# The y half of the negative hats on GpSimd, with GpSimd's program of the stage written out

## The chip, the cores and the metric

One core of one Trainium2 chip. The time is the device time of one execution in microseconds (us); of several runs the median is given. The engines are TensorE (PE; its weight loads are PEld), VectorE (DVE), ScalarE (ACT), GpSimd (POOL) and SyncE (SP). Each works through its own list of instructions in order; they meet at semaphores.

## The reference

Two blocks of a metaformer over an input of 16 images with 64 channels of 16 x 16 pixels: linear attention, a dense mixture of experts, a deformable convolution, and a second mixture of experts with two experts per token. The change lies in the deformable convolution:

```python
    out = _conv2d(x, offset_w, offset_b)              # 3x3, 27 channels out
    o1, o2, mask_raw = jnp.split(out, 3, axis=1)
    offset = jnp.concatenate([o1, o2], axis=1)
    mask = jax.nn.sigmoid(mask_raw)
...
    py = base_y.astype(x.dtype) + off[:, 0]
    px = base_x.astype(x.dtype) + off[:, 1]
    sampled = _bilinear_sample(x, py, px) * mask[None]
    return jnp.einsum('ckhw,ock->ohw', sampled, w.reshape(w.shape[0], C, K2))
```

Bilinear sampling of a tap at (py, px) is a sum over rows and columns, weighted with two hat functions: max(0, 1 - |py - s|) for the row s and the same with px for the column s. With 16 rows and 16 columns each tap has 16 y weights and 16 x weights; the sigmoid mask is multiplied into the x weights.

## The kernel before

Images go in pairs: PAIRS = 8, one image of a pair in each half of the partitions. Channels of the offset convolution are laid out as NCH = 36 coordinates per pixel (18 y coordinates, then 18 x coordinates, for 2 images and 9 taps), with the 18 mask channels behind them. HALF = 2 is the number of 128-pixel halves of an image.

For every pair p the hats stage does this (u = p % 2 chooses a buffer):

- GpSimd, `window(p)` (L343): copies a padded image pair into XW[u]. It waits until the offsets of pair p-2 are done (semaphore p_off).
- TensorE, `offsets(p)` (L648, L650): the 3x3 convolution from XW[u] into PSUM, after the window copy (g_xw).
- ScalarE, `offsets(p)` (L1035): copies that result to SBUF.
- TensorE, `to_pixel_rows(p)` (L663): brings it to pixels on partitions, in PSUM.
- VectorE, `distances(p)` (L1403): dist = coordinate - s for 16 values of s, 128 x 1152.
- ScalarE, `masks(p)` (L1042): the sigmoid.
- VectorE, `negative_hats(p)`: clears the sign of dist (L1410), then writes nhat = |dist| - 1. The y half is a tensor_scalar (L1412), the x half a scalar_tensor_tensor that also multiplies with the mask (L1414). Each half raises v_hat by one.
- ScalarE, `first_part(p)` (L1046): HT's fp16 first part, relu(-nhat), after both halves.
- VectorE, `second_part(p)` (L1420): the fp16 rest, min(nhat, 0) + first part. It raises v_lo.
- TensorE, `hats(p)` (L673): 18 transposes of HT into three PSUM banks; ScalarE, `hats(p)` (L1053): three copies out of them into HAT.

dist, nhat and mask have one buffer each. The order on each engine is fixed by the program: VectorE does distances(p+1), second_part(p), negative_hats(p+1). ScalarE does first_part(p), masks(p+1), offsets(p+2), hats(p-1). TensorE does to_pixel_rows(p+2), offsets(p+3), hats(p). A `Chain` makes VectorE wait for its own instruction: `hc` counts v_hc to 2p+1 after distances(p) and to 2p+2 after the sign clearing of pair p. GpSimd made the window and the leading part of pairs 0 and 1 ahead of the stage, then loops over the other windows, clears GB (L363) after the last offsets, and later casts the leading parts of pairs 2 to 7 (L350).

The weights (`taps`) follow the stage: TensorE spreads the hats of HAT over channels, VectorE multiplies y by x weights (L1443), TensorE gathers (L790).

Of the kernel before, what the change touches and what calls it, by code (L numbers as in the profile page):

```python
# [18 lines left out]
ALU = mybir.AluOpType  # L19
# [10 lines left out]
PAIRS = B // 2  # L30
# [11 lines left out]
NCH = 4 * K2  # L42
# [68 lines left out]
def metaformer(nc, x_in, packs, sel16_in, out):  # L111
    ctx = ExitStack()
    with ctx:
        def sb(name, shape, dt=F32):
            return ctx.enter_context(nc.sbuf_tensor(name, shape, dt))

        def sem(name):
            return ctx.enter_context(nc.semaphore(name))
# [14 lines left out]
        def w(name, i=None, k=None):  # L133
            return cols[name] if i is None else cols[name][:, i * k:(i + 1) * k]
# [82 lines left out]
        dist = sb("dist", [P, HALF, NCH, 16])  # L217
        nhat = sb("nhat", [P, HALF, NCH, 16])
# [12 lines left out]
        def bank(b):  # L231
            return PS[:, b, :]
# [20 lines left out]
        v_f, v_fc, v_lg, a_lg, p_f, a_gr = (sem(n) for n in ("v_f", "v_fc", "v_lg", "a_lg", "p_f", "a_gr"))  # L253
        p_w1, a_h1, p_w2, v_h2, p_wo, v_xf = (sem(n) for n in ("p_w1", "a_h1", "p_w2", "v_h2", "p_wo", "v_xf"))

        p_off, a_off, p_offT, a_mask, v_hat, a_hi, v_lo, p_hT, a_hat, v_hc = (sem(n) for n in
            ("p_off", "a_off", "p_offT", "a_mask", "v_hat", "a_hi", "v_lo", "p_hT", "a_hat", "v_hc"))
        g_xw, g_xh, v_xl, p_ik, a_ik, p_rx, p_rep, a_hx, v_M, p_S, v_xd = (sem(n) for n in
            ("g_xw", "g_xh", "v_xl", "p_ik", "a_ik", "p_rx", "p_rep", "a_hx", "v_M", "p_S", "v_xd"))

# [10 lines left out]
        def pair(t, p):  # L271
            return t[:, bass.ds(p * NPX, NPX)]
# [4 lines left out]
        def none_yet(p):  # L277
            return isinstance(p, int) and p == 0

        def bc(ap, axis, n):  # L280

            ap = ap.unsqueeze(axis)
            shape = list(ap.shape)
            shape[axis] = n
            return ap.broadcast_to(shape)
# [6 lines left out]
        def inner(rows, p):  # L292

            return XP[rows, bass.ds(p, 1), 1:1 + HH, 1:1 + WW].squeeze(1)
# [4 lines left out]
        @block.sync  # L299
        def _(sp):  # L300
            sp.dma_start(W[0][:, :], packs[0]).then_inc(s_w[0], 16)
            for q in range(QUADS):
                sp.dma_start(X_p[:, 2 * q:2 * q + 2, :], x_v[:, 2 * q:2 * q + 2, :]).then_inc(s_x[q], 16)
            for n in range(1, len(PACKS)):
                sp.dma_start(W[n][:, :], packs[n]).then_inc(s_w[n], 16)
            sp.dma_start(s16[:, :], sel16_in).then_inc(s_sel, 16)

            for q in range(QUADS):
                sp.wait_ge(v_xm, q + 1)
                sp.dma_start(out_v[:, 2 * q:2 * q + 2, :], X_p[:, 2 * q:2 * q + 2, :]).then_inc(s_out, 16)  # L310
            sp.wait_ge(s_out, 16 * QUADS)


        @block.gpsimd
        def _(pool):
            nc.gpsimd.memset(XP[:, :, :, :], 0.0).then_inc(g_pad, 1)
            nc.gpsimd.memset(gate0[:, :, :], 0.0).then_inc(g_pad, 1)


            def copy_pair(p, u):  # L320
                pool.wait_ge(v_xn, QUADS)
                if not (isinstance(p, int) and p < 2):
                    pool.wait_ge(p_qv, p * 2 - 2)
                nc.gpsimd.tensor_copy(XS[:, u, :], pair(XN, p)).then_inc(g_xs, 1)

            for u in range(2):
                copy_pair(u, u)
            with pool.Fori(1, PAIRS // 2) as b:
                p = b * 2
                for u in range(2):  # L330
                    copy_pair(p + u, u)


            pool.wait_ge(s_w[3], 16)
            nc.gpsimd.tensor_copy(wdp[:, 0, :], w("wd")).then_inc(g_wh, 1)
            pool.wait_ge(g_wh, 1)
            nc.gpsimd.tensor_tensor(wdp[:, 1, :], w("wd"), wdp[:, 0, :].bitcast(F32), ALU.subtract).then_inc(g_wp, 1)


            def window(p, u):  # L340
                if not (isinstance(p, int) and p < 2):
                    pool.wait_ge(p_off, p - 1)
                nc.gpsimd.tensor_copy(XW[:, u, :, :], XP[:, bass.ds(p, 1), :, :].squeeze(1)).then_inc(g_xw, 1)  # L343


            def leading_part(p, u):
                if not (isinstance(p, int) and p < 2):
                    pool.wait_ge(p_ik, (p - 1) * UNITS + 1)
                for i in range(2):
                    nc.gpsimd.tensor_copy(XC[:, u, i, :].rearrange("r (h w) -> r h w", h=HH), inner(slice(P), p))\  # L350
                        .then_inc(g_xh, 1)

            pool.wait_ge(v_xn, 2 * QUADS + 1)
            for u in range(2):
                window(u, u)
            for u in range(2):
                leading_part(u, u)
            with pool.Fori(1, PAIRS // 2) as b:
                pool.wait_ge(v_xn, b + 2 * QUADS + 1)
                for u in range(2):  # L360
                    window(b * 2 + u, u)
            pool.wait_ge(p_off, PAIRS)
            nc.gpsimd.memset(GB[:, :, :], 0.0).then_inc(g_pad, 1)  # L363
            with pool.Fori(1, PAIRS // 2) as b:
                for u in range(2):
                    leading_part(b * 2 + u, u)
# [531 lines left out]
        def _(act):  # L898
# [66 lines left out]
            with act.Fori(0, PAIRS // 2 - 1) as b:  # L965
                for u in range(2):
                    p = b * 2 + u
# [69 lines left out]
            def masks(p, u):  # L1037
                act.wait_ge(v_hc, 2 * p + 1)
                if not none_yet(p):
                    act.wait_ge(v_hat, 2 * p)  # L1040
                rows = bank(ROW_BANKS[u])[:, 0:HALF * C].rearrange("r (j n) -> r j n", j=HALF)
                fn(mask[:, :, :], rows[:, :, NCH:NCH + NCH // 2], ACT.Sigmoid).then_inc(a_mask, 1)  # L1042

            def first_part(p, u):
                act.wait_ge(v_hat, 2 * p + 2)
                fn(HT[:, u, :, :, 0, :], nhat[:, :, :, :].rearrange("r j (g c) s -> r (j g) c s", c=4), ACT.Relu,  # L1046
                   scale=-1.0).then_inc(a_hi, 1)

# [17 lines left out]
            def ahead(p, u):  # L1066
                first_part(p, u)
                if none_yet(p):
                    first_projected(range(4, UNITS))
                if not (isinstance(p, int) and p + 1 >= PAIRS):  # L1070
                    masks(p + 1, 1 - u)
                if not (isinstance(p, int) and p + 2 >= PAIRS):
                    offsets(p + 2, u)
                if not none_yet(p):
                    hats(p - 1)
# [8 lines left out]
            deviation_of(QUADS - 1)  # L1084
            load_table(SIGMOID)
            masks(0, 0)
            offsets(1, 1)
            first_projected(range(2, 4))
# [72 lines left out]
        def _(dve):  # L1161
            tt, ts, stt, red = (nc.vector.tensor_tensor, nc.vector.tensor_scalar, nc.vector.scalar_tensor_tensor,
                                nc.vector.tensor_reduce)
# [110 lines left out]
            with dve.Fori(0, PAIRS // 2 - 1) as b:  # L1274
                for u in range(2):
                    p = b * 2 + u
# [119 lines left out]
            def distances(p, u):  # L1396
                dve.wait_ge(p_offT, p + 1)
                rows = bank(ROW_BANKS[u])[:, 0:HALF * C].rearrange("r (j n) -> r j n", j=HALF)
                hc.turn(p)
                if not none_yet(p):  # L1400
                    dve.wait_ge(v_hat, 2 * p)

                hc.link(tt(dist[:, :, :, :], bc(rows[:, :, 0:NCH], 3, 16), bc(bc(w("iota"), 1, NCH), 1, HALF),  # L1403
                           ALU.subtract))

            def negative_hats(p):

                if not none_yet(p):
                    dve.wait_ge(v_lo, p)
                hc.link(ts(dist[:, :, :, :].bitcast(I32), dist[:, :, :, :].bitcast(I32), 0x7fffffff, None,  # L1410
                           ALU.bitwise_and))
                ts(nhat[:, :, 0:NCH // 2, :], dist[:, :, 0:NCH // 2, :], -1.0, None, ALU.add).then_inc(v_hat, 1)  # L1412
                dve.wait_ge(a_mask, p + 1)
                stt(nhat[:, :, NCH // 2:NCH, :], dist[:, :, NCH // 2:NCH, :], -1.0, bc(mask[:, :, :], 3, 16), ALU.add,  # L1414
                    ALU.mult).then_inc(v_hat, 1)

            def second_part(p, u):
                dve.wait_ge(v_hat, 2 * p + 2)
                dve.wait_ge(a_hi, p + 1)
                stt(HT[:, u, :, :, 1, :], nhat[:, :, :, :].rearrange("r j (g c) s -> r (j g) c s", c=4), 0.0,  # L1420
                    HT[:, u, :, :, 0, :], ALU.min, ALU.add).then_inc(v_lo, 1)

            distances(0, 0)
            negative_hats(0)
            scaled(2, QUADS - 1, 0, 5, within_borders)
            with dve.Fori(0, PAIRS // 2 - 1) as b:
                for u in range(2):
                    p = b * 2 + u
# [216 lines left out]
```

## Time and profile before

| | us |
|---|---|
| median of 3 runs | 501.89 (501.76 to 502.85) |
| profiled execution | 500.98 |
| its span, first to last instruction | 499.2 |
| busy: PE / DVE / ACT / POOL | 454.9 / 293.2 / 279.8 / 20.2 |
| the hats stage, first L1403 to end of the last L1420 | 169.7 to 215.6 |

Each row of a timeline is one instruction, or a run of like ones (xN), with its start in the span, its duration, engine, line and operands; in brackets stands the idle time ahead of it and what ended it. Matmuls are pipelined, so the duration of a run of them is from the first start to the last modelled end.

### The profile page before, as it was taken

Reading aid. Unit: us, or ns where it says so; the run is one execution under the profiler, and the core shown is the slowest. Engines: PE = TensorE matmul, PEld = TensorE weight load, DVE = VectorE, ACT = ScalarE, POOL = GpSimd, SP = SyncE. Lnnn points to the kernel's source line nnn. Section 1 sums busy time; section 2 is a strip of 40 time slices with the busy share of each in tenths; the row PEclk is TensorE's granted clock in tenths of the full one; section 3 lists DMA queues with packets and bytes.
Section 4 is the critical chain, followed back from the end, with each engine's and each line's share of the span. In section 5 each row is a group of like instructions: output and inputs, shape, how many; then the busy total and the mean of one; then the engine's idle time right before and its main releaser. Section 6 shows DMA issues by size and latency. Waiting matters only on the chain.

```text
span 499.2 us, 8319 instructions
## 1 busy us (share of the span) xinstructions
PE 454.9 (91%) x3044; PEld 210.2 (42%) x3044; DVE 293.2 (59%) x440; ACT 279.8 (56%) x524; POOL 20.2 (4%) x41
## 2 busy tenths in 40 slices
PE   8679899889999888779999999999989999999995
PEld 3356555344333456434444444444533333333331
DVE  3756777436555669937677767768274333333333
ACT  4615545743554447774444444443756777677773
POOL 2100100000010000300000000000000000000000
PEclk9959999989999999899999999999999999999999
DMA  8200000000000000000000000000000000000000
GB/s 312 105 2 1 0 0 0 1 0 1 1 2 1 0 1 1 1 1 1 0 2 1 1 1 1 0 1 2 1 0 0 1 21 2 21 1 0 22 0 22
DMA packets 3070, 6.67 MB, mean 13 GB/s; under 512 B 224, under 2 KB 2400, under 8 KB 2912
## 3 DMA queue, kind: packets, MB, share of 16 engines
q1 hardware_dynamic: 3040, 6.24, 3.4%
q8 instruction: 22, 0.36, 0.3%
q14 instruction: 8, 0.07, 0.0%
HBM read 5.20 MB, written 1.05 MB: 13 GB/s over the span
## 4 chain that ended last, share of the span: by engine, by line
PE 68%; DVE 18%; issue 6%; ACT 6%; POOL 1%; DVEq 1%; ACTq 0%; POOLq 0%
PE PS L790 12%; PE PS L843 12%; PE PS L857 11%; PE PS L686 5%; DVE sq L1443 3%; PE PS L559 3%; PE PS L616 3%; PE PS L768 3%; PE PS L465 2%; PE PS L633 2%; DVE HT L1420 2%; PE PS L386 2%; PE PS L382 2%; DVE dist L1403 2%; PE PS L778 1%
## 5 line engine op out<-in xcount | busy, mean ns | idle before, releaser
L1443 DVE TENSOR_TENSOR sq<-PS,Z 128x1024 f32<-128x1024 f32 x72 | 88.1, 1224 | 37.9 <-PE PS L778 34.5
L1140 ACT ACTIVATE arena<-PS,W 128x512 f32<-128x512 f32 x128 | 77.5, 687 | 32.9 <-PE PS L843 32.8
L790 PE MATMUL PS<-sq,IK 128*64 128x256 f32 x576 | 78.0, 391 | 5.4 <-DVE sq L1443 2.8
L1511 DVE SCALAR_TENSOR_TENSOR arena<-PS,W,arena 128x512 f32<-128x512 f32 x32 | 24.0, 750 | 73.7 <-PE PS L857 70.9
L843 PE MATMUL PS<-XN,W 64*128 64x512 f32 x256 | 64.1, 616 | 0.5 <-ACT arena L1140 0.5
L857 PE MATMUL PS<-arena,W 128*64 128x512 f32 x256 | 62.2, 605 | 0.0
L1101 ACT ACTIVATE Z<-PS 128x512 f32<-128x512 f32 x72 | 42.9, 596 | 29.8 <-PE PS L768 14.9
L790 PEld LDWEIGHTS PS<-sq,IK 128*64 128x64 f32 x576 | 35.5, 136 | 32.4 <-DVE sq L1443 15.0
L1064 ACT ACTIVATE IK<-PS 128x512 f32<-128x512 f32 (+1 forms) x40 | 22.0, 555 | 42.3 <-PE PS L686 42.3
L843 PEld LDWEIGHTS PS<-XN,W 64*128 64x128 f32 x256 | 21.9, 186 | 40.0 <-ACT arena L1140 25.0
L1353 DVE SCALAR_TENSOR_TENSOR arena<-PS,nbi,arena 128x512 f32<-128x512 f32 x32 | 22.5, 746 | 21.6 <-PE PS L616 21.6
L1018 ACT ACTIVATE arena<-PS,bi,sc 128x512 f32<-128x512 f32 x32 | 23.1, 772 | 18.5 <-PE PS L559 18.5
L686 PE MATMUL PS<-wdp,XC 128*128 128x64 f32 (+1 forms) x128 | 31.5, 362 | 0.2 <-ACT IK L1064 0.2
L857 PEld LDWEIGHTS PS<-arena,W 128*64 128x64 f32 x256 | 15.4, 136 | 38.2 <-issue 29.2
L778 PE MATMUL PS<-arena,s 32*128 32x256 f16 x288 | 28.1, 273 | 0.0
L686 PEld LDWEIGHTS PS<-wdp,XC 128*128 128x128 f32 x128 | 17.4, 189 | 14.7 <-issue 13.8
L1514 DVE TENSOR_TENSOR X<-X,arena 128x512 f32 x32 | 22.1, 692 | 1.5
L909 ACT ACTIVATE sq<-PS 128x512 f32<-128x512 f32 x16 | 9.5, 594 | 22.0 <-PE PS L382 22.0
L1135 ACT ACTIVATE arena<-PS 128x512 f32<-128x512 f32 x32 | 19.6, 611 | 3.9 <-PE PS L848 3.9
L768 PE MATMUL PS<-arena,s 32*128 32x256 f16 x144 | 20.2, 278 | 1.2 <-ACT Z L1101 1.2
L940 ACT ACTIVATE arena<-W,arena 128x4 f32<-128x4 f32 x16 | 4.7, 292 | 28.7 <-DVE arena L1206 28.7
L382 PE MATMUL PS<-X,W 128*128 128x512 f32 x32 | 16.9, 622 | 3.6 <-DVE X L1294 2.8
(167 smaller groups left out, 608.8 us busy)
## 6 DMA issues: line engine op xcount, KB each, us to landing
W<-pack SPq DMA_DIRECT2D x1, 1568.0 KB, 12.3
X<-x SPq DMA_DIRECT2D x4, 256.0 KB, 4.1
out<-X SPq DMA_DIRECT2D x4, 256.0 KB, 2.2
W<-pack SPq DMA_DIRECT2D x1, 776.0 KB, 9.0
W<-pack SPq DMA_DIRECT2D x1, 742.0 KB, 7.5
W<-pack SPq DMA_DIRECT2D x1, 419.5 KB, 6.2
s<-sel SPq DMA_DIRECT2D x1, 352.0 KB, 12.4
W<-pack SPq DMA_DIRECT2D x1, 192.0 KB, 2.5
```

The source lines that it names most:

```text
L382: mm(bank(b), w("centre"), quad(X, q), start=True, stop=True).then_inc(p_cen, 1)
L686: last = mm(o, XC[:, u, i, h * P:(h + 1) * P], wdp[:, part, lo * C:hi * C], start=(part == 0), stop=(part == 1))
L768: last = mm(PS[:, i, s * NPX:(s + 1) * NPX], w("selx")[of_hat(ch), :], hat_rows(p, ch), start=True, stop=True)
L778: last = mm(PS[:, 2 + 2 * s + i, h * NPX:(h + 1) * NPX], w("sely", h, P)[of_hat(ch), :], hat_rows(p, ch), start=True, stop=True)
L790: last = mm(PS[i * C:(i + 1) * C, 7, u * NPX:(u + 1) * NPX], IK[:, u, i, h, k * C:(k + 1) * C], M[:, s, i, h, :], start=(k == 0 and h == 0 ...
L843: mm(bank(UP_BANKS[2 * c + i]), w("mw1")[own, at:at + P], quad(XN[own, :], q), start=True, stop=True)\
L857: last = mm(PS[i * C:(i + 1) * C, 3 + g % 2, :], w("mw2", 2 * (g % E1) + c, C), H[:, (4 * g + 2 * c + i) % 8, :], start=(c == 0), stop=(c ...
L1018: fn(h1[:, (c % 2) * 2 + i, :], bank(i), ACT.Relu, scale=sc1[:, c:c + 1], bias=bi1[:, c:c + 1])\
L1101: fn(hx[:, s, :, :], PS[:, 0:2, s * NPX:(s + 1) * NPX], ACT.Copy).then_inc(a_hx, 1)
L1140: fn(H[:, n % 8, :], bank(UP_BANKS[2 * c + i]), ACT.Gelu, bias=w("mb1")[:, 2 * e + c:2 * e + c + 1])\
L1443: tt(M[:, s, :, :, :], PS[:, 2 + 2 * s:4 + 2 * s, :].rearrange("r i (h n) -> r i h n", h=HALF), bc(hx[:, s, :, :], 2, HALF), ALU.mult).the ...
L1511: stt(zw[:, g % 2, :], bank(3 + g % 2), w("mb2")[:, g:g + 1], wrep[:, g % 2, :], ALU.add, ALU.mult)\
```

## The change

GpSimd takes over the y half of nhat, `negative_y(p)`, with a semaphore of its own, g_hat. VectorE keeps the x half, so that v_hat now counts one per pair. Who waited for both halves (first_part, second_part and the next distances, which overwrite dist) waits for v_hat and g_hat. GpSimd's loop over windows becomes straight code, in which negative_y(p-1) stands behind window(p). The wait ahead of the memset of GB goes, as the last negative_y implies it.

```diff
-            with pool.Fori(1, PAIRS // 2) as b:
+            def negative_y(p):
+
+                pool.wait_ge(v_hc, 2 * p + 2)
+                if not none_yet(p):
+                    pool.wait_ge(v_lo, p)
+                nc.gpsimd.tensor_scalar(nhat[:, :, 0:NCH // 2, :], dist[:, :, 0:NCH // 2, :], -1.0, None, ALU.add)\
+                    .then_inc(g_hat, 1)
+
+            negative_y(0)
+            for b in range(1, PAIRS // 2):
                 pool.wait_ge(v_xn, b + 2 * QUADS + 1)
                 for u in range(2):
                     window(b * 2 + u, u)
-            pool.wait_ge(p_off, PAIRS)
+                    negative_y(b * 2 + u - 1)
+            negative_y(PAIRS - 1)
             nc.gpsimd.memset(GB[:, :, :], 0.0).then_inc(g_pad, 1)
...
             def masks(p, u):
                 act.wait_ge(v_hc, 2 * p + 1)
                 if not none_yet(p):
-                    act.wait_ge(v_hat, 2 * p)
+                    act.wait_ge(v_hat, p)
...
             def first_part(p, u):
-                act.wait_ge(v_hat, 2 * p + 2)
+                act.wait_ge(v_hat, p + 1)
+                act.wait_ge(g_hat, p + 1)
...
                 if not none_yet(p):
-                    dve.wait_ge(v_hat, 2 * p)
+                    dve.wait_ge(v_hat, p)
+                    dve.wait_ge(g_hat, p)
...
-                ts(nhat[:, :, 0:NCH // 2, :], dist[:, :, 0:NCH // 2, :], -1.0, None, ALU.add).then_inc(v_hat, 1)
                 dve.wait_ge(a_mask, p + 1)
...
             def second_part(p, u):
-                dve.wait_ge(v_hat, 2 * p + 2)
+                dve.wait_ge(v_hat, p + 1)
+                dve.wait_ge(g_hat, p + 1)
                 dve.wait_ge(a_hi, p + 1)
```

## Rows read from the trace of the kernel before

**Rows 1.** The page: the chain that ended last, shares by engine.

```profile
PE 68%; DVE 18%; issue 6%; ACT 6%; POOL 1%; DVEq 1%; ACTq 0%; POOLq 0%
```

**Rows 2.** The chain in order of time: start us, us, what.

```profile
184.02 1.37 DVE dist L1403
...
212.30 0.68 DVE nhat L1414
```

**Rows 3.** Timeline of VectorE: pairs 0 and 1, pair 3, the stage's end.

```profile
174.40 0.76 DVE L1414 SCALAR_TENSOR_TENSOR nhat<-dist,mask 128x576 f32<-128x576 f32 x1 [2.02 <-ACT mask L1042]
...
182.06 0.76 DVE L1410 TENSOR_SCALAR dist<-dist 128x1152 int32<-128x1152 int32 x1
182.85 0.46 DVE L1412 TENSOR_SCALAR nhat<-dist 128x576 f32<-128x576 f32 x1
183.23 0.75 DVE L1414 SCALAR_TENSOR_TENSOR nhat<-dist,mask 128x576 f32<-128x576 f32 x1
...
191.71 0.76 DVE L1410 TENSOR_SCALAR dist<-dist 128x1152 int32<-128x1152 int32 x1
...
212.22 0.75 DVE L1414 SCALAR_TENSOR_TENSOR nhat<-dist,mask 128x576 f32<-128x576 f32 x1
214.27 1.36 DVE L1420 SCALAR_TENSOR_TENSOR HT<-nhat,HT 128x1152 f16<-128x1152 f32 x1 [1.30 <-ACT HT L1046]
```

**Rows 4.** Timeline of ScalarE: hat copies and the next first part.

```profile
185.77 2.22 ACT L1053 ACTIVATE arena<-PS 128x1024 f16 x3
188.76 1.16 ACT L1046 ACTIVATE HT<-nhat 128x1152 f16<-128x1152 f32 x1 [0.76 <-DVE nhat L1414]
```

**Rows 5.** Timeline of TensorE: rows(2), offsets(3), transposes of pair 0.

```profile
181.33 0.65 PE L663 MATMUL PS<-W,OFF 128*128 128x64 f32 x4 [1.18 <-ACT OFF L1035]
181.91 2.16 PE L650 MATMUL PS<-Z,W 128*64 128x256 f32 x17
184.22 1.18 PE L673 MATMUL PS<-ident,HT 128*128 128x128 f16 x18
```

**Rows 6.** Timeline of GpSimd: window copy of pair 3.

```profile
173.98 0.46 POOL L343 COPY Z<-XP 128x324 f32 x1 [5.97 <-PE PS L648]
```

**Rows 7.** Timeline, all engines: GpSimd's nearest operations and hops from and to it.

```profile
15.40 0.69 DVE L1184 TENSOR_TENSOR XN<-PS,sq 128x512 f32<-128x512 f32 x1 [0.76 <-ACT sq L917]
16.15 0.74 POOL L324 COPY arena<-XN 128x256 f32<-128x256 f32 x2 [13.07 <-DVE XN L1184]
16.66 0.33 PEld L418 LDWEIGHTS PS<-arena,W 64*128 64x128 f32 x4 [2.20 <-DVE XN L1184]
60.60 0.67 POOL L335 CAST wdp<-W 128x576 fp32r<-128x576 f32 x1
61.35 1.40 POOL L337 TENSOR_TENSOR wdp<-W,wdp 128x576 fp32r<-128x576 f32 x1
```

**Rows 8.** Timeline of GpSimd and VectorE: casts beside VectorE's work.

```profile
204.70 1.36 DVE L1420 SCALAR_TENSOR_TENSOR HT<-nhat,HT 128x1152 f16<-128x1152 f32 x1
205.11 1.20 POOL L350 CAST XC<-XP 128x256 fp32r x1
206.09 0.83 DVE L1410 TENSOR_SCALAR dist<-dist 128x1152 int32<-128x1152 int32 x1
206.26 0.92 POOL L350 CAST XC<-XP 128x256 fp32r x1
...
232.44 0.75 POOL L350 CAST XC<-XP 128x256 fp32r x2 [25.25 <-PE PS L686]
```

**Rows 9.** Timeline of TensorE; stretches: us, sum, PE busy (instructions), granted clock, DMA.

```profile
207.43 0.69 PE L673 MATMUL PS<-ident,HT 128*128 128x128 f16 x5 [1.54 <-ACT arena L1053]
216.41 0.78 PE L673 MATMUL PS<-ident,HT 128*128 128x128 f16 x11 [1.36 <-ACT arena L1053]
...
206.00:207.00 1.00, 0.00 (x0) 0.99 0.00 0
...
210.00:211.00 1.00, 1.00 (x3) 0.80 0.00 0
```

More of the change, by code:

```diff
@@ L254, in metaformer @@
         p_w1, a_h1, p_w2, v_h2, p_wo, v_xf = (sem(n) for n in ("p_w1", "a_h1", "p_w2", "v_h2", "p_wo", "v_xf"))
-        p_off, a_off, p_offT, a_mask, v_hat, a_hi, v_lo, p_hT, a_hat, v_hc = (sem(n) for n in
-            ("p_off", "a_off", "p_offT", "a_mask", "v_hat", "a_hi", "v_lo", "p_hT", "a_hat", "v_hc"))
+        p_off, a_off, p_offT, a_mask, v_hat, g_hat, a_hi, v_lo, p_hT, a_hat, v_hc = (sem(n) for n in
+            ("p_off", "a_off", "p_offT", "a_mask", "v_hat", "g_hat", "a_hi", "v_lo", "p_hT", "a_hat", "v_hc"))
         g_xw, g_xh, v_xl, p_ik, a_ik, p_rx, p_rep, a_hx, v_M, p_S, v_xd = (sem(n) for n in
```

## The prediction

> **What bounds the kernel now.** I read the page first. TensorE carries most of the chain that ended last, but VectorE carries 18% of it [rows 1]: an average over stages with different limits, so I looked for the stage that this change edits. The chain in order of time shows it. Up to 212.98 us, through seven pairs, each piece of the chain is a VectorE instruction of the hats stage [rows 2]: per pair the distances (L1403), the second part (L1420), the sign clearing (L1410) and the negative rest (L1412 and L1414). In VectorE's timeline the instructions of a pair follow each other at 0.03 us or overlap [rows 3]. From the L1410 of pair 1 (182.06) to that of pair 3 (191.71) two pairs take 9.65 us. The last L1414 ends at 212.97 and the L1414 of pair 1 at 183.98: six pairs in 28.99 us. So what leaves VectorE here can count in full, if nothing else takes its place.
>
> ScalarE, TensorE and GpSimd have slack in the same stretch. ScalarE does first part, mask, offsets copy and three hat copies, and then waits 0.76 us for L1414 [rows 4]. TensorE does rows, offsets and transposes in some 4 of 4.8 us [rows 5]. GpSimd only makes window copies of 0.46 us, each as soon as the offsets of two pairs earlier are done: pair 3's at 173.98, well ahead of its use at 181.91 [rows 5, 6].
>
> **What is removed.** L1412 lasts 0.46 us, but L1414 starts 0.38 us after it does (182.85 and 183.23), so VectorE loses 0.38 us per pair [rows 3]. Pair 0 gains nothing: its L1414 waits for the mask until 174.40 [rows 3]. For seven pairs that is 2.7 us, the whole of what can be gained.
>
> **What GpSimd's half costs.** No tensor_scalar on GpSimd is in this trace. The nearest row is the cast L335, one fp32 input of the same 128x576 size: 0.67 us. The other end is L337, two inputs of that size: 1.40 us [rows 7]. I take 0.67, as the new operation has one input; 1.40 stays for the range. A copy starts 0.06 us after the VectorE instruction that releases it (15.40 plus 0.69 to 16.15) [rows 7]. By itself the y half would end 0.73 us after L1410, beside a L1414 that ends 0.78 us after it (0.03 and 0.75). So alone it would just be hidden.
>
> The Trainium skill (GPSIMD Engine Reference, 3.1) gives 1.8 cycles per element at 1.2 GHz as a best case for a tight loop, an estimate of 0.86 us for 576 elements; the cast and the copies here are faster than that.
>
> **It doesn't run alone.** L1414 reads two SBUF tensors, dist and mask, while GpSimd reads dist. The trace has one such meeting. The cast of 205.11 runs under an L1420, which also reads two SBUF tensors: it takes 1.20 us, and ends at 206.31, 0.25 us after that L1420 (204.70 plus 1.36). The next one runs under L1410 and takes 0.92 us, ending 0.26 us after it (206.09 plus 0.83 to 207.18) [rows 8]. Two such casts at 232.44 together take 0.75 us [rows 8], beside an instruction that reads PSUM and one SBUF tensor. That L1410 lost only 0.07 us (0.83 for 0.76). So GpSimd stood nearly all of the time under VectorE's instruction and did its work after it.
>
> The Trainium skill (SBUF — State Buffer, "Who interferes with whom") puts it as an exclusive lock on a shared port, taken by a VectorE instruction with two SBUF inputs or by a GpSimd one that reads, whichever comes first, the other standing for the whole of it. The two casts agree for GpSimd; had VectorE been the one that came second, both halves would also be done in sequence, so the sum below is the same by either order.
>
> L1414 starts 0.03 us after L1410, GpSimd 0.06 us, so I let L1414 win. A cast of 256 elements then needs 0.25 us after it; 576 elements need the difference of the two casts alone more (0.67 less 0.40), so 0.52 us. From the end of the sign clearing to the complete negative rest, for which VectorE's distances(p+1) and ScalarE's first_part(p) wait: 0.03 + 0.75 + 0.52 = 1.30 us instead of 1.16 (182.82 to 183.98). The overlap is lost and 0.14 us on top.
>
> **What is moved: the window copies.** In the written-out program the window copy of pair p+2 stands behind negative_y(p) on GpSimd's queue. Behind the copy stands much: TensorE's offsets(p+2), and behind those in TensorE's order the transposes hats(p-1); on ScalarE the copy offsets(p+2), behind it the hat copies of p-1, behind those first_part(p+1), for which VectorE's second part waits. That closes a ring over two pairs, from one negative_y's end to the second next one's [rows 3 to 8]:
> - window copy: 0.03 + 0.46
> - to TensorE (0.11, as from the first copy's end at 16.55 to the weight load of 16.66), offsets 181.91 to 184.22: 0.11 + 2.31
> - the first 8 of 18 transposes, which start over some 1.0 us, and the hop: 0.45 + 0.05 (ScalarE's offsets copy lies beside them)
> - three hat copies, 185.77 to 187.99: 2.22
> - first part: 0.03 + 1.16
> - second part: 0.11, the hop of before, + 1.36
> - L1410, L1414 and the rest of GpSimd's half: 0.03 + 0.76 + 1.30.
>
> Sum 10.38 us, against 9.65 now. VectorE's own sequence would need only 1.39 + 1.39 + 0.79 + 1.33, so 4.9 us a pair or 9.8 for two; the ring is later and sets the pace. From negative_y(1) to negative_y(7) there are three rings: 31.14 us against 28.99, so +2.15. The first of them begins at 182.82 + 1.30 = 184.12 instead of 183.98: +0.14. After the last L1414 first part, copies and transposes follow as before. Together **+2.3 us**.
>
> **TensorE's clock.** In the ring TensorE stands, as it now does not: from the end of rows(2) at 181.98 to offsets(3) at some 184.7, so 2.7 us; in the later rings 1.5 to 2.5 us. The granted clock fell to 0.50 (1.2 GHz) in a stand of 1.54 us, from 205.89 to 207.43 (two such stands are in the trace, one is shown); behind a stand of 1.36 it stayed at 1.00 [rows 9]. So it should fall at least once here. In the stand shown the fall comes at 207.0, 1.1 us after TensorE stopped, and lasts to about 210.6, as the slice from 210 to 211 has a mean of 0.80. Put to a stand from 181.98, it ends near 186.7, with 2.0 us of offsets(3) at half rate: about 1.0 us lost, on the ring. I count two falls in three rings, +2.0 (bounds: none, and three).
>
> **Small parts.** The memset of GB and the casts of pair 2 move behind negative_y(7); their readers come in the next stage and after it, so nothing. VectorE gets back the 0.07 us that a cast cost it [rows 8]. The loop's register operations on GpSimd go: nothing waits for them. Masks wait for v_hat one step coarser, at the same event.
>
> **How the numbers follow.** The sum is +4.3 us on the profiled execution, 500.98 us with a span of 499.2; the median of the runs shown, 501.89, is 0.9 above it, so I predict 501.89 + 4.3 = 506.2.
>
> **Rivals.**
> - The clock holds: stands of 1.5 us are near the border. The sum is then +2.3: 504.2. Chance 0.15, against the forecast's 0.55.
> - GpSimd's tensor_scalar goes at the rate of L337: 0.73 us more in each ring and in negative_y(1), 4 x 0.73 = 2.9, so +7.2: 509.1. For it: no row shows this operation. Chance 0.10.
> - No contention: the meeting of 205 us isn't repeated, as mask is small and repeated. The ring is then 10.38 - 1.30 + 0.73 = 9.81, +0.5 over three; the first begins 0.43 earlier: 501.9. Chance 0.10.
> - Faster, the change does what it says: the halves overlap and the ring has slack, because some hops in it are shorter or transposes come sooner than I set them. It decides where the ring falls under VectorE's own sequence, two times 4.36 = 8.7 us; then 0.37 us a pair over seven pairs come off: -2.6, 499.3. Against it are ScalarE's 2.22 and TensorE's 2.31 in sequence in that ring. Chance 0.10.
>
> What a measurement of this kernel can tell from no change is about 0.2%, 1.0 us. Slower by more: 0.55 + 0.15 + 0.10 = 0.80; same: 0.10; faster: 0.10. The range runs from just above the case without contention to three falls or a slow GpSimd: 502.4 to 509.6.
>
> **What would show it.** Right, if from abs to dist 1.3 to 1.4 us pass where it is 1.20 now, with GpSimd's row near 1.2 us instead of 0.67; if the window copy of pair 3 starts near 184.1 and offsets(3) right behind; if VectorE's L1420 begins to wait for ScalarE's first part; and if PEclk shows 0.50 between 183 and 205 us. Wrong, if GpSimd's rows are 0.7 us beside a normal L1414, or if L1420 follows L1403 at 0.03 us throughout: then the ring doesn't bind. If the stage's last L1414 ends before 212.97, the whole of this falls.

## The result: slower by 2.4%

The changed kernel takes 514.38 us (median of 4 runs, 513.31 to 514.58) against 502.37 us of the kernel before: a ratio of 1.0238, with a 95% interval of 1.0207 to 1.0268. The profiled execution has a span of 511.5 us against 499.2, so 12.3 us are to be found. The page of the changed kernel has one new group, and GpSimd has come onto the chain (answers to [rows 1]; columns of the second line: busy us, mean ns of one, idle us before and its releaser):

```profile
PE 69%; DVE 14%; ACT 7%; issue 6%; POOL 3%; DVEq 0%; ACTq 0%; POOLq 0%
...
L363 POOL TENSOR_SCALAR nhat<-dist 128x576 f32<-128x576 f32 x8 | 17.2, 2145 | 64.8 <-DVE dist L1422 64.8
```

The lines of the file have moved: L1422 is the sign clearing (L1410 before), L1425 the x half (L1414), L1415 the distances (L1403), L1432 the second part (L1420), L1057 the first part, L1064 the hat copies, L660 the offsets, L683 the transposes.

The chain in order of time shows the ring of the forecast twice, link by link: second part, sign clearing, GpSimd's half, window copy, offsets, transposes, hat copies, first part, second part. From 208.75 to 222.9 us it goes through VectorE and GpSimd alone, with no window copy and no TensorE in it (answers to [rows 2]; start us, us, what):

```profile
180.11 1.37 DVE HT L1432
181.51 0.77 DVE dist L1422
...
182.35 2.21 POOL nhat L363
184.57 0.41 POOL Z L343
...
185.02 4.10 PE PS L660 x17
...
189.52 1.01 PE PS L683 x16
...
191.13 1.29 ACT arena L1064 x2
192.42 1.06 ACT HT L1057
...
193.60 1.37 DVE HT L1432
...
195.84 2.21 POOL nhat L363
...
208.75 2.23 POOL nhat L363
...
211.10 1.37 DVE dist L1415
...
212.49 1.37 DVE HT L1432
...
214.73 2.23 POOL nhat L363
```

Two links are far from what was forecast: GpSimd's half lasts 2.21 us (forecast 1.24, from 0.06 to 1.30 us after the sign clearing), and the offsets last 4.10 us (2.16 before, [rows 5]). The timelines of GpSimd and VectorE show the first, for pair 0, where the x half waits for the mask, and for pair 1 (answers to [rows 3, 8]):

```profile
171.39 1.65 POOL L363 TENSOR_SCALAR nhat<-dist 128x576 f32<-128x576 f32 x1 [32.88 <-DVE dist L1422]
173.89 0.76 DVE L1425 SCALAR_TENSOR_TENSOR nhat<-dist,mask 128x576 f32<-128x576 f32 x1 [2.59 <-ACT mask L1052]
...
182.30 0.76 DVE L1425 SCALAR_TENSOR_TENSOR nhat<-dist,mask 128x576 f32<-128x576 f32 x1
182.35 2.21 POOL L363 TENSOR_SCALAR nhat<-dist 128x576 f32<-128x576 f32 x1 [8.90 <-DVE dist L1422]
184.70 1.36 DVE L1415 TENSOR_TENSOR dist<-PS,W 128x1152 f32<-128x1152 f32 x1 [1.64 <-POOL nhat L363]
```

Alone it takes 1.65 us, beside the x half 2.21; the x half takes 0.76 us either way. The stretches of TensorE show the second, the granted clock in the column behind PE's busy time (answers to [rows 9]); the lines below them are from TensorE's timeline, the offsets of the third ring and the end of the stage:

```profile
182.00:184.00 2.00, 0.00 (x0) 0.00 (x0) 1.02 (x2) 0.00 (x0) 1.65 (x1) 0.63 0.00 0
184.00:186.00 2.00, 0.98 (x6) 0.60 (x8) 1.30 (x1) 1.16 (x1) 0.97 (x2) 0.50 0.00 0
...
188.00:190.00 2.00, 2.00 (x18) 1.02 (x15) 1.00 (x2) 0.38 (x1) 1.67 (x1) 0.66 0.00 0
...
200.00:202.00 2.00, 2.00 (x11) 0.77 (x8) 1.93 (x3) 0.00 (x0) 0.18 (x1) 0.50 0.00 0
...
212.00:214.00 2.00, 2.00 (x22) 1.35 (x18) 1.93 (x3) 0.50 (x3) 0.00 (x0) 1.00 0.03 8
```

```profile
211.51 2.13 PE L660 MATMUL PS<-Z,W 128*64 128x256 f32 x17 [3.08 <-POOL Z L343]
...
226.42 1.67 PE L683 MATMUL PS<-ident,HT 128*128 128x128 f16 x18 [2.56 <-ACT arena L1064]
227.88 3.15 PE L401 MATMUL PS<-still 128*128 128x512 f32 x4
```

(In these stretches the five busy times are PE, PEld, DVE, ACT and POOL; the clock stands behind them.) It fell three times in the stage, near 182.5, 199.6 and 226.9 us, and once more right behind it, from 233.7 to 237.1. In the third ring TensorE stood for 3.08 us ahead of the offsets, and the clock stayed at 1.00.

Where the 12.3 us are, by the same marks in both profiles:

| stretch | before | after | difference |
|---|---|---|---|
| start to the first distances | 169.73 | 169.15 | -0.58 |
| to the complete negative rest of pair 1 (183.98; 184.56) | 14.25 | 15.41 | +1.16 |
| to that of pair 7 (212.97; 222.92) | 28.99 | 38.36 | +9.37 |
| to the first y by x product (220.84; 232.53) | 7.87 | 9.61 | +1.74 |
| rest (the fourth fall lies in it) | 278.36 | 278.97 | +0.61 |

### The profile page after: what moved, and what is told of

It is laid out like the page before. It is cut to its first block, busy times and chain, and to the rows that moved or that the text cites. A ratio compares the mean times of both kernels' runs of the same rounds, so it can differ in the third digit from the quotient of the medians.

```text
span 511.5 us, 8333 instructions
## 1 busy us (share of the span) xinstructions
PE 458.6 (90%) x3044; PEld 211.8 (41%) x3044; DVE 290.0 (57%) x432; ACT 280.4 (55%) x524; POOL 36.6 (7%) x49
## 4 chain that ended last, share of the span: by engine, by line
PE 69%; DVE 14%; ACT 7%; issue 6%; POOL 3%; DVEq 0%; ACTq 0%; POOLq 0%
PE PS L800 12%; PE PS L853 12%; PE PS L867 11%; PE PS L696 5%; DVE sq L1455 3%; PE PS L569 3%; PE PS L626 3%; PE PS L778 3%; POOL nhat L363 2%; PE PS L475 2%; PE PS L660 2%; PE PS L643 2%; PE PS L396 2%; PE PS L392 2%; PE PS L788 1%
## 5 line engine op out<-in xcount | busy, mean ns | idle before, releaser
L660 PE MATMUL PS<-Z,W 128*64 128x256 f32 x144 | 22.2, 431 | 10.7 <-POOL Z L343 10.7
L363 POOL TENSOR_SCALAR nhat<-dist 128x576 f32<-128x576 f32 x8 | 17.2, 2145 | 64.8 <-DVE dist L1422 64.8
## 6 DMA issues: line engine op xcount, KB each, us to landing
s<-sel SPq DMA_DIRECT2D x1, 352.0 KB, 12.3
```

Source lines behind the costliest of these rows:

```text
L363: nc.gpsimd.tensor_scalar(nhat[:, :, 0:NCH // 2, :], dist[:, :, 0:NCH // 2, :], -1.0, None, ALU.add)\
L660: return mm(o, w("woff", t, C), src, start=start, stop=stop)
```

## The experiments

Theory A: GpSimd's operation was mis-sized. Rival B: it is long because of VectorE beside it. Theory C: the order of GpSimd's program, the ring, carries most; with F: the falls of TensorE's clock in it. Rival G: the ring's own waits are longer than summed.

**e6_forms**, the operation by itself: the kernel before with eight more operations on GpSimd in its idle time (wd are 576 columns of weights, pr a spare tensor, pr4 and three() the same columns as 2x18x16).

```diff
+probe(nc.gpsimd.tensor_copy(pr[:, :], wd))
+probe(nc.gpsimd.tensor_scalar(pr[:, :], wd, -1.0, None, ALU.add))
+probe(nc.gpsimd.tensor_scalar(pr[:, 0:K // 2], wd[:, 0:K // 2], -1.0, None, ALU.add))
+probe(nc.gpsimd.tensor_scalar(pr4, three(wd), -1.0, None, ALU.add))
+probe(nc.gpsimd.tensor_scalar(pr[:, :], wd, -1.0, None, ALU.mult))
+probe(nc.gpsimd.tensor_scalar(pr[:, :], wd, -1.0, 1.0, ALU.add, ALU.mult))
+probe(nc.gpsimd.tensor_tensor(pr[:, :], wd, wd, ALU.add))
+probe(nc.gpsimd.tensor_copy(pr4, three(wd)))
```

> The kernel before with eight extra GpSimd operations one after the other in GpSimd's idle time near 63 us, all from one pack of weights into a spare tensor: copy 576, tensor_scalar add 576, the same of 288, the same as 2x18x16 by pattern, tensor_scalar mult 576, tensor_scalar with two operations, tensor_tensor 576 in fp32, copy by pattern. Theory A: each tensor_scalar of 576 elements takes 1.6 to 1.7 us whatever its pattern and operation, the copies 0.67, tensor_tensor 1.40; the 288 one gives the fixed part. Rival D, the pattern 2x18x16 makes it slow: only that row is near 1.65 and the flat one near 0.7. Rival B: all near 0.7, so that even the first row of the changed kernel was slowed by VectorE.

Timeline of GpSimd, in the order of the diff (the last copy, 0.66 us again, is left out):

```profile
63.38 0.66 POOL L351 COPY pr<-W 128x576 f32<-128x576 f32 x1
64.13 1.67 POOL L352 TENSOR_SCALAR pr<-W 128x576 f32<-128x576 f32 x1
65.88 0.93 POOL L353 TENSOR_SCALAR pr<-W 128x288 f32<-128x288 f32 x1
66.89 1.65 POOL L354 TENSOR_SCALAR pr<-W 128x576 f32<-128x576 f32 x1
68.62 1.65 POOL L355 TENSOR_SCALAR pr<-W 128x576 f32<-128x576 f32 x1
70.36 0.67 POOL L356 TENSOR_SCALAR pr<-W 128x576 f32<-128x576 f32 x1
71.11 1.14 POOL L357 TENSOR_TENSOR pr<-W 128x576 f32<-128x576 f32 x1
...
```

With one operation tensor_scalar takes 1.65 us, whatever the pattern and the operation: 0.74 us for 288 elements more, 2.6 ns each. With two operations it takes 0.67, as a copy. So A holds for the size, and the second operation is the surprise. The pattern is not the cause, and VectorE (rival B) accounts only for what lies between 1.65 and 2.21 us. The time, 502.04 in one run, is that of the kernel before.

**e1_copy**, the change with the operation at the size that was forecast (the -1 is left out):

```diff
-nc.gpsimd.tensor_scalar(nhat[:, :, 0:NCH // 2, :], dist[:, :, 0:NCH // 2, :], -1.0, None, ALU.add)
+nc.gpsimd.tensor_copy(nhat[:, :, 0:NCH // 2, :], dist[:, :, 0:NCH // 2, :])
```

> GpSimd's tensor_scalar is replaced by a plain copy of the same 128x576 elements (the -1 is left out, so nhat's y half is wrong by 1). Theory A, the operation itself was mis-sized: the copy lasts 1.2 to 1.3 us beside L1425 instead of 2.21, the negative rest is complete 1.30 us after the sign clearing, the ring over two pairs is near 10.4 us, and the time comes out where the forecast put the change: 505 to 507 us. Rival B, it is the meeting with VectorE that makes GpSimd long: the copy lasts some 2 us as well and the time stays near 514. Rival C, order and clock carry most of the loss: the time stays above 510.

Timelines of VectorE and GpSimd, pair 1:

```profile
183.79 0.76 DVE L1425 SCALAR_TENSOR_TENSOR nhat<-dist,mask 128x576 f32<-128x576 f32 x1
183.82 1.26 POOL L363 COPY nhat<-dist 128x576 f32<-128x576 f32 x1 [9.89 <-DVE dist L1422]
```

The copy lasts 1.26 us and ends 0.53 us after the x half (185.08 and 184.55), as forecast (0.52). The time does not follow: 512.07 us, ratio 1.0170 (1.0087 to 1.0253), far over the 505 to 507 that A expected. In the profiled execution the three rings still take 37.91 us together (the copies of pairs 1 and 7 end at 185.08 and 222.99), against 38.36 in the changed kernel, and the clock is at 0.50 for part of each. The operation's size alone doesn't explain the result; C keeps its share.

**e3_order_only**, the order without GpSimd's half:

```diff
+def after_hats(p):
+    pool.wait_ge(v_hat, 2 * p + 2)
...
-with pool.Fori(1, PAIRS // 2) as b:
+after_hats(0)
+for b in range(1, PAIRS // 2):
     pool.wait_ge(v_xn, b + 2 * QUADS + 1)
     for u in range(2):
         window(b * 2 + u, u)
-pool.wait_ge(p_off, PAIRS)
+        after_hats(b * 2 + u - 1)
+after_hats(PAIRS - 1)
```

> Only the order changes: VectorE computes both halves as before, GpSimd's program is written out and each window waits until the negative rest of two pairs earlier is complete. Theory A: ring of 0.49 + 0.11 + 2.31 + 0.50 + 2.22 + 1.19 + 1.47 + 0.79 + 1.20 = 10.3 us against 9.65, three times, +1.9, and 0 to 2 us for falls of TensorE's clock: 504 to 507. Rival C: most of the 12 us, so above 510. If the ring doesn't bind without GpSimd's half: 502 to 503.

510.95 us, ratio 1.0141 (1.0050 to 1.0232). In the median the order alone costs most of what the whole change costs. Its four runs go with the clock: 513.93 and 513.73 us at a mean granted clock of 0.961, 506.92 and 508.16 us at 0.975; the profile is that of 513.93. GpSimd's timeline gives the rings as the distance of every second window copy, 12.80 and 12.88 us; the stretches (us, PE busy, granted clock) give the clock:

```profile
186.50 0.46 POOL L343 COPY Z<-XP 128x324 f32<-128x324 f32 x1 [8.84 <-DVE nhat L1420]
...
199.30 0.46 POOL L343 COPY Z<-XP 128x324 f32<-128x324 f32 x1 [7.60 <-DVE nhat L1420]
...
212.18 0.46 POOL L343 COPY Z<-XP 128x324 f32<-128x324 f32 x1 [7.68 <-DVE nhat L1420]
```

```profile
189.00:192.00 3.00, 3.00 (x18) 0.50 0.00 0
...
201.00:204.00 3.00, 3.00 (x16) 0.50 0.00 0
...
213.00:216.00 3.00, 3.00 (x16) 0.50 0.02 5
```

The clock is down in each of the three rings. Whether that makes them long, or only goes with it, is the next question.

**e8_order_fills**, the same order, with idle matmuls where TensorE would stand:

```diff
 if not (isinstance(p, int) and p + 3 >= PAIRS):
+    if u == 0:
+        fill(3, 6)
     offsets(p + 3, 1 - u)
```

> The order of e3_order_only (VectorE computes both halves, windows wait), and on TensorE three idle matmul groups of 128x512 ahead of the offsets of pairs 3, 5 and 7, into a bank that nobody reads, so that TensorE doesn't stand there. Theory F, TensorE's clock is what makes the moved windows dear: the granted clock stays at 1.00 from 183 to 220 us, a ring takes 10.3 to 10.7 us instead of 12.8, and the time falls from 511 to 504 to 506. Rival G, the ring's own waits are longer than summed: rings stay near 12.8 at full clock and the time near 510.

GpSimd's timeline and the stretches of TensorE:

```profile
187.67 0.46 POOL L343 COPY Z<-XP 128x324 f32<-128x324 f32 x1 [8.84 <-DVE nhat L1422]
...
199.67 0.46 POOL L343 COPY Z<-XP 128x324 f32<-128x324 f32 x1 [6.80 <-DVE nhat L1422]
...
210.03 0.46 POOL L343 COPY Z<-XP 128x324 f32<-128x324 f32 x1 [5.17 <-DVE nhat L1422]
```

```profile
186.00:189.00 3.00, 3.00 (x5) 0.54 0.00 0
...
201.00:204.00 3.00, 3.00 (x38) 1.00 0.00 0
```

In the first ring the clock fell in spite of the idle matmuls: 12.00 us. In the second it held, and the ring takes 10.36 us, where 10.38 - 1.30 + 1.20 = 10.28 was the sum for this order. So F holds and G falls: the ring was summed rightly, and a fall costs it 12.84 - 10.36 = 2.5 us. The time, 508.4 us (ratio 1.0116, 1.0095 to 1.0137), stays above the 504 to 506 expected. The profiled execution, 510.99 us, has one fall left and reaches the stage at 172.88 us, 3.1 later than before; it is the longest of the four, and what kept the others (507.08 to 508.51) above 506 isn't shown.

**e7_fills**, four idle groups at the same place in the changed kernel itself:

```diff
+    if u == 0:
+        fill(4, 6)
     offsets(p + 3, 1 - u)
```

> The changed kernel as it is, with four idle matmul groups of 128x512 on TensorE ahead of the offsets of pairs 3, 5 and 7, as in e8_order_fills. Theory F: the clock stays at 1.00 in the rings, which then take 11.3 to 12.0 us each (10.3 of the order and about 1 of the longer tensor_scalar) instead of 13.5, 12.9 and 12.0; some 3 us come off: 510 to 512. Rival G, the falls only coincide with waiting that would be there anyway: 513 to 515.

511.49 us, ratio 1.0178 (1.0155 to 1.0202), against 514.38 without them: 2.9 us come back, as F expected. The profiled execution took 518.99 us, far above the others (510.17 to 511.89), so its trace is not drawn on.

**e2_windows_ahead**, GpSimd's half kept, the ring taken away:

```diff
-negative_y(0)
 for b in range(1, PAIRS // 2):
     pool.wait_ge(v_xn, b + 2 * QUADS + 1)
     for u in range(2):
         window(b * 2 + u, u)
-        negative_y(b * 2 + u - 1)
+        negative_y(b * 2 + u - 2)
+negative_y(PAIRS - 2)
 negative_y(PAIRS - 1)
```

> GpSimd's tensor_scalar stays, but each window copy stands ahead of the y half of two pairs earlier instead of behind it. Theory A: the ring is gone, TensorE no longer waits for a window and its clock holds; VectorE's own sequence paces: sign clearing to distances 2.30 us instead of 1.20 on seven pairs, +7.7 us, so 509 to 511. Rival C, the order is the main cause: 502 to 505. If the ring were a by-product only: 514.

510.05 us, ratio 1.0142 (1.0077 to 1.0207). VectorE's timeline, pair 1:

```profile
183.50 0.76 DVE L1422 TENSOR_SCALAR dist<-dist 128x1152 int32<-128x1152 int32 x1
...
186.70 1.36 DVE L1415 TENSOR_TENSOR dist<-PS,W 128x1152 f32<-128x1152 f32 x1 [1.64 <-POOL nhat L363]
```

From the sign clearing's end (184.26) to the distances 2.44 us pass where it was 1.20. GpSimd's half without any ring costs some 7 to 8 us, the ring without GpSimd's half some 7 to 9, both together 12, so the two don't add. The reason is in the pace of VectorE: from GpSimd's half of pair 1 to that of pair 7 six pairs take 35.82 us here (186.57 to 222.39), where they took 28.99 before and 38.36 in the changed kernel. With the long half VectorE's own sequence is already nearly as slow as the ring with its clock falls. The clock did not hold throughout as expected: in the profiled execution, at 513.37 us the longest of five, it is at 0.51 from 195 to 198 us, which did not change this pace.

**e9_two_op_ahead** and **e10_psum_mask**, towards a version that works. e9 is e2 with the two-operation form; e10 also puts the mask into PSUM:

```diff
-nc.gpsimd.tensor_scalar(nhat[...], dist[...], -1.0, None, ALU.add)
+nc.gpsimd.tensor_scalar(nhat[...], dist[...], -1.0, 1.0, ALU.add, ALU.mult)
...
-mask = sb("mask", [P, HALF, NCH // 2])
+mask = bank(6)[:, 0:NCH].rearrange("r (j n) -> r j n", j=HALF)
```

> The changed kernel with the windows ahead (as e2_windows_ahead), and GpSimd's tensor_scalar written with two operations (add -1, then multiply by 1), which took 0.67 us alone in e6_forms against 1.65 for the one with one operation. Theory A: beside L1425 it takes 1.26 us as the copy did; sign clearing to distances 1.35 us instead of 1.20, seven times, +1.0 us: 503 to 505. If the two-operation form is slow beside VectorE (2.2 us): 510 as e2_windows_ahead.

> As e9_two_op_ahead, and the mask lies in PSUM, so that VectorE's x half reads one SBUF tensor beside GpSimd's y half (the first projections and the idle matmuls change banks for it). Theory A with the meeting through SBUF: GpSimd's half takes 0.67 us and ends about with the x half, sign clearing to distances 0.80 to 0.85 us; 0.35 to 0.4 us come off on seven pairs: 499.5 to 500.5. If the meeting isn't through SBUF reads: 1.26 us as in e9_two_op_ahead, and 503 to 505.

Timelines of VectorE and GpSimd, e9 and then e10:

```profile
184.01 0.76 DVE L1425 SCALAR_TENSOR_TENSOR nhat<-dist,mask 128x576 f32<-128x576 f32 x1
184.06 1.24 POOL L363 TENSOR_SCALAR nhat<-dist 128x576 f32<-128x576 f32 x1 [8.62 <-DVE dist L1422]
```

```profile
183.42 0.75 DVE L1426 SCALAR_TENSOR_TENSOR nhat<-dist,PS 128x576 f32<-128x576 f32 x1
183.47 0.67 POOL L364 TENSOR_SCALAR nhat<-dist 128x576 f32<-128x576 f32 x1 [8.63 <-DVE dist L1423]
```

Beside an x half with two SBUF inputs GpSimd's half takes 1.24 us, beside one with a single SBUF input 0.67. This settles what the meeting of the two halves hangs on; the Trainium skill (SBUF — State Buffer, "Who interferes with whom") says the same of a VectorE instruction with at most one SBUF input, outside its two-port modes. e9 takes 503.19 us (1.0026, 1.0014 to 1.0038), as expected (503 to 505).

In e10 the hats stage, first distances (170.26) to first product (218.64), takes 48.38 us against 51.11: the 2.7 us that the change could bring. The total, expected at 499.5 to 500.5, didn't show it: 502.35 us (0.9998, 0.9970 to 1.0025), and 502.46 when it was run again (**e10b_psum_mask**; 0.9990, 0.9967 to 1.0013).

> e10_psum_mask a second time beside e12_logits_between on the same chip: 501 to 503 if its clock falls at 358 us as in its first profile, 498 to 499.5 if that fall was chance.

The stretches of e10 show why: later, behind the row of small logits matmuls, the clock falls, where that of the kernel before stayed at 1.00 from 340 to 400 us:

```profile
356.00:358.00 2.00, 2.00 (x19) 0.94 0.03 8
358.00:360.00 2.00, 2.00 (x6) 0.50 0.00 0
...
366.00:368.00 2.00, 2.00 (x8) 0.50 0.00 0
368.00:370.00 2.00, 2.00 (x10) 1.00 0.00 0
```

**e11_logits_fill** puts an idle group behind the first and the last logits, **e12_logits_between** sets the logits between the first expert matmuls (both on e10; the edit of e12 is shown):

```diff
-pe.wait_ge(v_xn, 3 * QUADS + 2)
-logits1(1)
...
+pe.wait_ge(v_xn, 3 * QUADS + 2)
 up(0, 0)
-for q in range(2, QUADS):
+for q in range(1, QUADS):
     pe.wait_ge(v_xn, 3 * QUADS + q + 1)
     last = logits1(q)
+    if q == 2:
+        up(0, 1)
 last.then_inc(p_g, 1)
-up(0, 1)
```

> e10_psum_mask, whose hats stage is 2.7 us shorter than before but whose clock falls from 358 to 368 us, after a row of small logits matmuls; here one idle matmul group of 128x512 (0.86 us) stands behind the first logits and one behind the last. If that fall ate the gain: the clock stays at 1.00 there, 3 us come back for 1.7 us of idle matmuls, and the time is 499.5 to 501 against 502.4 of e10_psum_mask and some 501.8 of the kernel before. If the fall only moves elsewhere: 502 to 504.

> e10_psum_mask with another order of TensorE's work behind the last layer norm: the small logits matmuls of the second, third and fourth quarter stand between the first expert matmuls instead of in two rows, with nothing added. If the clock's fall at 358 us ate the gain of the hats stage and the row of small matmuls brings it on: the clock stays at 1.00 there and the time is 498.5 to 500 against some 501.8 before. If the fall comes anyway: 501 to 503.

e11: 501.16 us (0.9992, 0.9978 to 1.0006). e12: 500.75 us (0.9985, 0.9974 to 0.9997), the only version here whose interval is clear of the kernel before, by 0.15%. In neither was the fall gone: in e12's profile the clock is at 0.50 from 362 to 370 us, in e11's at 0.63 and 0.52 from 362 to 366. Both times lie between the two forecasts. So the fall there is shown, and in the profile of e10 so is its cost: from the first of these logits matmuls to the transposes of the gates TensorE needs 18.09 us (355.91 to 374.00), where the kernel before needed 14.31 (358.12 to 372.43). These 3.8 us are more than the 2.7 won in the stage. That the same holds in the other runs stays argued. Two executions of e10's program, without a trace, took 496.95 us at a mean granted clock of 0.988 and 497.54 at 0.984, where most ran at 0.974 to 0.976: there the clock must have held for longer, though where isn't shown.

**e5_act_y**, the y half on ScalarE, between the second and third hat copy of the kernel before:

```diff
+fn(nhat[:, :, 0:NCH // 2, :], dist[:, :, 0:NCH // 2, :], ACT.Copy, bias=-1.0).then_inc(g_hat, 1)
```

> The kernel before with the y half on ScalarE instead (a Copy with bias -1, between the second and third hat copy), windows as before. VectorE loses 0.38 us a pair, ScalarE gets some 0.65. ScalarE's 1.16 + 0.4 + 2.2 + 0.65 stay under 4.5 us with the y half beside the x half; period 4.4 to 4.6 us instead of 4.83: 500 to 501.5. If ScalarE becomes the bound because the y half waits behind the copies: 502 to 504.

502.65 us (1.0020, 0.9991 to 1.0049): no gain in the time, though from the first distances (171.42) to the first product (220.05) 48.6 us pass, 2.5 less than before, so that ScalarE did not become the bound of the stage. As in e10 the clock falls later: its mean from 360 to 380 us is 0.83, where it was 1.00.

## Why the prediction was wrong

Its direction was right, its size was not: +4.3 us forecast, +12.3 in the profile.

- **What bounds, and what could be won.** Right. e10 takes 2.7 us off the stage, the sum of seven times 0.38.
- **"I take 0.67, as the new operation has one input; 1.40 stays for the range."** This step failed. tensor_scalar with one operation takes 1.65 us alone, above the upper end as well. The row with two inputs was no bound: in e6 tensor_tensor, with two inputs, takes 1.14 us, less than tensor_scalar with one. The rival with L337's rate had the right direction and was given 0.10. From the sign clearing to the complete rest 2.29 us pass (182.27 to 184.56) instead of 1.30: 0.99 us more, once ahead of pair 1 and once in each ring, 4.0 us.
- **"the ring is later and sets the pace."** It held for a half that is complete after 1.30 us and failed with 2.29. The ring over two pairs contains GpSimd's half once, VectorE's own sequence contains it twice. The ring comes to 10.38 + 0.99 = 11.37 us. VectorE's own sequence takes 11.95, as the third ring (210.97 to 222.92), the chain of which goes through VectorE and GpSimd alone, and e2, which has no ring, show. So in the changed kernel the ring sets the pace only where the clock has fallen, in the first two. The rival with L337's rate missed the same: its half makes VectorE's sequence 11.26 us and the ring 11.11.
- **The meeting.** Right: 0.52 us after the x half forecast, 0.53 measured for the copy, and VectorE lost nothing.
- **The ring.** Right in its links, which the chain shows twice, and in its sum where the clock holds (10.36 against 10.28 in e8). e3 shows that it binds without GpSimd's half too.
- **"about 1.0 us lost, on the ring. I count two falls in three rings."** Mis-sized. In e3 a fall costs a ring 2.5 us. I let it last 3.6 us from a fall in mid-stand, as in [rows 9] (by the mean of 0.80 it was 3.4, to 210.4); in the changed kernel the clock stays down until about 189.4, so that the whole of offsets(3) goes at half rate, 185.02 to 189.46, 4.44 us for 2.31. The first ring loses 2.1 us so, the second 1.1 in the offsets and 0.4 ahead of its first hat copy, the third none. That there were two falls in the rings was luck: all three stands (3.62, 3.56 and 3.08 us) are longer than the 1.54 that I went by, and by it the clock should have fallen three times.
- **"After the last L1414 first part, copies and transposes follow as before."** Failed: a third fall at the stage's end stretched transposes (1.17 to 1.67) and idle matmuls (1.94 to 3.15), +1.7 us. The stand before it is 2.56 us, which the longer half of pair 7 brought about: with the shorter copy in e1 the stand is 1.83 us, the clock stays at 1.00, and from the rest of pair 7 to the first product 7.93 us pass, as before (7.87).
- **The range.** Its upper end, 509.6, is the sum of neither case that it names: three falls give 507.2, a slow GpSimd 509.1.

In sum: 2.3 us of the ring, as forecast; 4.0 of the operation in it; 3.7 of the clock in the first two rings (2.0 forecast); 0.6 in the third, where VectorE's own sequence is longer than the ring (11.95 and 11.37); 1.7 of the clock behind the rings; 0.61 - 0.58 outside the stage. That makes the 12.3. Without its ring the changed kernel would still need 35.82 us for the six pairs (e2), so of the 9.4 that these pairs lost, 6.8 come from the operation in VectorE's sequence and only 2.5 from the ring and its clock.

## What to carry to other kernels

An operation that no trace shows on its engine is to be measured alone before it is placed: a like operation's row was no bound, even from above. When an operation turns out longer, every candidate for the bound is to be summed again, with the number of times that the operation stands in each: here once in the ring, twice in VectorE's own sequence. When an instruction is put into another engine's queue, first read what stands behind it there: here a copy of 0.46 us that had run early was put behind the new work, and that alone cost about as much as the new work alone, mostly through TensorE's clock. And where TensorE is made to stand, its clock belongs into the sum at the length of the whole next piece of work, at the end of the stage too.

## What the runs showed of the hardware

- GpSimd's tensor_scalar of 128x576 fp32 takes 1.65 us with one operation and 0.67 with two; tensor_tensor 1.14 us with an fp32 output, 1.40 with the rounding output of L337 in the same trace. The estimate of 0.86 us from the Trainium skill (GPSIMD Engine Reference, 3.1) is half of the first and above the second; the measurement decides.
- An x half with two SBUF inputs holds GpSimd up by 0.56 to 0.60 us (1.65 to 2.21, 0.67 to 1.24, 0.66 to 1.26); with one SBUF input it doesn't (0.67). This is shown for the x half only: beside the sign clearing, which has one SBUF input, a cast took 0.92 us instead of 0.40 [rows 8].
- The length of TensorE's stand did not decide whether its clock fell: behind 1.54 us the matmuls ran at 0.50 [rows 9], behind 3.08 us, in the third ring, at 1.00.
- The clock can fall in work as well as in stands: near 199.6 us in the changed kernel, 1.1 us after the offsets had begun; at 186.2 in e8, within idle matmuls that ran since 185.45; at 357.8 in e10, within matmuls that followed each other without a gap from 355.91 on.
